# Two PSUM banks for the candidate, one for transposes, two first norms on ScalarE, and new orders in a fused GRU graph kernel

### Which function is being tuned?

```python
A = (adj != 0).astype(x.dtype)
h = jnp.maximum(_layernorm(x, axis=-1), 0.0)
for l in range(5):
    m = jnp.einsum('bnd,de->bne', h, weight[l])
    agg = jnp.einsum('bij,bid->bjd', A, m)
    h = _gru_cell(agg, h, w_ih, w_hh, b_ih, b_hh)
x = x + h * mask[..., None]
h = jnp.maximum(_layernorm(x, axis=-1), 0.0)
d = (jnp.sum(adj, axis=-1) + 1e-05) ** (-0.5)
y = jnp.einsum('bnm,bmo->bno', d[..., :, None] * adj * d[..., None, :], h @ weight1)
return x + y + bias

# _gru_cell: r = sigmoid(i_r + h_r); z = sigmoid(i_z + h_z)
#            n = tanh(i_n + r * h_n); return (1 - z) * n + z * h
```

### Which lines change?

The candidate (input part, tanh, product with 1 - z) no longer has a buffer in SBUF: all three steps work in place in PSUM, where units take turns in two banks. The next unit but one may write its bank only when h is formed (`h_done`) rather than when the sum is taken (`cand_done`). The transposes get by with one bank instead of two, so each waits for `t_lo` of the one before it, or for `u_lo_done` where the weights of a layer were put in that bank. The special banks of units 1 and 2 go. The first norm of graphs 2 and 3 is made on ScalarE as relu(scale * x + shift), with a small negation on VectorE and a small product on GpSimd for the shift. The lists of steps of TensorE, ScalarE, VectorE and GpSimd are written anew. The arithmetic on TensorE is the same but for the number of `warm_up` and `keep_up` products.

```diff
-        ps_r, ps_z, ps_hn, ps_in = bank("ps_r"), bank("ps_z"), bank("ps_hn"), bank("ps_in")
-        ps_t0, ps_t1, ps_p0, ps_p1 = bank("ps_t0"), bank("ps_t1"), bank("ps_p0"), bank("ps_p1")
-        t_bank = [(ps_t0, ps_t1)[k % 2] for k in range(UNITS)]
-        p_bank = [(ps_p0, ps_p1)[k % 2] for k in range(UNITS)]
-        t_bank[2], p_bank[1] = ps_t1, ps_p0
-        r_bank, hn_bank = [ps_r] * UNITS, [ps_hn] * UNITS
-        r_bank[1], hn_bank[1] = ps_t0, ps_p1
-        u_bank = [ps_in, ps_t1, ps_t1, ps_t1, ps_t1]
-        end_t, end_g, end_y = [ps_t0, ps_t1] * 2, [ps_p0, ps_p1] * 2, [ps_hn, ps_r, ps_in, ps_z]
+        ps_t, ps_r, ps_z, ps_hn = bank("ps_t"), bank("ps_r"), bank("ps_z"), bank("ps_hn")
+        ps_p, ps_in = [bank("ps_p0"), bank("ps_p1")], [bank("ps_in0"), bank("ps_in1")]
+        u_bank = [ps_in[0], ps_t, ps_t, ps_t, ps_t]
+        unite_after = [None, 3, 5, 9, 13]
+        end_t, end_g, end_y = [ps_t, ps_t, ps_in[0], ps_in[1]], ps_p * 2, [ps_hn, ps_r, ps_t, ps_z]
...
             def flip(k):
...
-                if 2 <= k <= 3:
-                    pe.wait_ge(t_lo, k)
-                if k == 4:
-                    pe.wait_ge(r_done, 2)
-                if k == 5:
-                    pe.wait_ge(u_lo_done, 2)
-                if k > 5:
-                    pe.wait_ge(t_lo, k - 1)
-                if k in (7, 11, 15):
-                    pe.wait_ge(u_lo_done, (k + 5) // 4)
+                if k - 1 in unite_after:
+                    pe.wait_ge(u_lo_done, unite_after.index(k - 1) + 1)
+                elif k:
+                    pe.wait_ge(t_lo, k)
...
             def new_p(k):
-                if k:
-                    pe.wait_ge(cand_done, k)
-                gate_p_hi(ps_in, 2, k, True)
-                gate_p_lo(ps_in, 2, k).then_inc(in_ready, 1)
+                if k >= 2:
+                    pe.wait_ge(h_done, k - 1)
+                gate_p_hi(ps_in[k % 2], 2, k, True)
+                gate_p_lo(ps_in[k % 2], 2, k).then_inc(in_ready, 1)
...
# ScalarE
+            def norm1(c):
+                act.wait_ge(shift1_done[c], 1)
+                for t in range(K):
+                    last = nc.scalar.activation(tile(h0[c], t), tile(xs[c], t), ACT.Relu,
+                                                bias=shift1[c][:, t:t + 1], scale=inv1[c][:, t:t + 1])
+                last.then_inc(h0_by_act[c], 1)
...
             def candidate(k):
                 act.wait_ge(cand_done, k + 1)
-                a = cand[graph(k)][:]
+                a = ps_in[k % 2][:, 0:N]
                 nc.scalar.activation(a, a, ACT.Tanh, bias=b_ih[:, 2:3]).then_inc(n_done, 1)
...
# VectorE
+            def negate_mean(c):
+                dve.wait_ge(norm1_by_dve[c], MOMENTS1)
+                nc.vector.tensor_scalar(minus_mean1[c][:], mv1[c][:, 0, :], -1.0, None, ALU.mult).then_inc(norm1_by_dve[c], 1)
...
             def add_in(k):
-                c = graph(k)
+                a = ps_in[k % 2][:, 0:N]
                 dve.wait_ge(in_ready, k + 1)
                 dve.wait_ge(rhn_done, k + 1)
-                nc.vector.tensor_tensor(cand[c][:], ps_in[:, 0:N], rhn[c][:], ALU.add).then_inc(cand_done, 1)
+                nc.vector.tensor_tensor(a, a, rhn[graph(k)][:], ALU.add).then_inc(cand_done, 1)
 
             def new_part(k):
-                c = graph(k)
+                a = ps_in[k % 2][:, 0:N]
                 dve.wait_ge(z_done, k + 1)
                 dve.wait_ge(n_done, k + 1)
-                nc.vector.scalar_tensor_tensor(cand[c][:], z_g[c][:], 1.0, cand[c][:], ALU.subtract,
-                                               ALU.mult).then_inc(zn_done, 1)
+                nc.vector.scalar_tensor_tensor(a, z_g[graph(k)][:], 1.0, a, ALU.subtract, ALU.mult).then_inc(zn_done, 1)
 
             def new_h(k):
...
-                nc.vector.tensor_tensor(h[c][:], zh[c][:], cand[c][:], ALU.subtract).then_inc(h_done, 1)
+                nc.vector.tensor_tensor(h[c][:], zh[c][:], ps_in[k % 2][:, 0:N], ALU.subtract).then_inc(h_done, 1)
...
# the VectorE list, its start
-            stats1(0); moments1(0); add_eps(0); stats1(1); norm1(0); moments1(1); add_eps(1); bias_rz()
-            stats1(2); t_low(0); moments1(2); norm1(1); add_eps(2); first_n_lo(0); edges(0); first_n_lo(1)
-            t_low(1); norm1(2); edges(1); u_low(0); p_low(0); stats1(3); t_low(2); moments1(3); first_n_lo(2)
-            add_eps(3); edges(2); p_low(1); edges(3); reset_h(0); norm1(3); add_in(0); reset_h(1); p_low(2)
+            stats1(0); moments1(0); add_eps(0); bias_rz(); norm1(0); stats1(1); moments1(1); stats1(2)
+            add_eps(1); t_low(0); moments1(2); first_n_lo(0); add_eps(2); edges(0); negate_mean(2); norm1(1)
+            edges(1); u_low(0); p_low(0); stats1(3); t_low(1); first_n_lo(1); moments1(3); add_eps(3); edges(2)
+            negate_mean(3); reset_h(0); p_low(1); t_low(2); first_n_lo(2); edges(3); reset_h(1); add_in(0)
...
# the TensorE list, its start and its end
-            warm_up(12); flip(0); warm_up(3); r_h(0); z_h(0); flip(1); hn(0); unite(0); gather_hi(0)
-            gather_lo(0); r_h(1); flip(2); hn(1); r_hi(0); r_lo(0); z_p(0); gather_hi(1); gather_lo(1); new_p(0)
-            z_h(1); r_h(2); r_hi(1); r_lo(1); z_p(1); gather_hi(2); gather_lo(2); hn(2); flip(3); z_h(2)
+            warm_up(12); flip(0); warm_up(4); z_h(0); r_h(0); warm_up(1); unite(0); gather_hi(0); gather_lo(0)
+            flip(1); hn(0); gather_hi(1); r_hi(0); r_lo(0); z_p(0); new_p(0); flip(2); gather_lo(1); r_h(1)
+            z_h(1); r_hi(1); gather_hi(2); hn(1); r_lo(1); z_p(1); new_p(1); flip(3); gather_lo(2); r_h(2)
...
-            z_p(18); flip_end(1); r_h(19); r_hi(19); r_lo(19); hn(19); z_h(19); z_p(19); new_p(19); flip_end(2)
-            conv_g(0); keep_up(1); conv_y(0); keep_up(1); flip_end(3); keep_up(2); conv_g(1); conv_g(2)
-            conv_y(1); conv_g(3); conv_y(2); conv_y(3)
+            flip_end(1); r_h(19); r_hi(19); r_lo(19); hn(19); z_h(19); new_p(19); z_p(19); flip_end(2)
+            keep_up(7); flip_end(3); conv_g(0); conv_g(1); conv_y(0); conv_g(2); conv_y(1); conv_g(3); conv_y(2)
+            conv_y(3)
```

More of the change, by code:

```diff
@@ L79, in build @@
         p_hi, p_lo = per(B, "p_hi", [P, N], F32R), per(B, "p_lo", [P, N], F32R)
-        r_g, z_g, rhn, zh, cand = (per(B, n, [P, N]) for n in ("r_g", "z_g", "rhn", "zh", "cand"))
+        r_g, z_g, rhn, zh = (per(B, n, [P, N]) for n in ("r_g", "z_g", "rhn", "zh"))
         x2, x3, t2, h2 = per(B, "x2_", [P, N]), per(B, "x3_", [P, N]), per(B, "t2_", [P, N]), per(B, "h2_", [P, N])
@@ L109, in build @@
                              "n_done", "h_hi_done"))
-        h2_by_act, g_done, y_scaled = (by_graph(n) for n in ("h2_by_act", "g_done", "y_scaled"))
+        h0_by_act, h2_by_act, g_done, y_scaled = (by_graph(n) for n in ("h0_by_act", "h2_by_act", "g_done", "y_scaled"))
         warm_ready, b_rz_done, u_lo_done, nlo_first, t_lo, p_lo_done, rhn_done, cand_done, zn_done, h_done = (
@@ L120, in build @@
                              "h_lo_done", "zh_done"))
-        inv1_done, inv2d_done, x3_done, y_by_pool = (
-            by_graph(n) for n in ("inv1_done", "inv2d_done", "x3_done", "y_by_pool"))
-        STATS1, MOMENTS1, VE1, H0 = K, 2 * K, 2 * K + 1, 2 * K + 2
+        inv1_done, shift1_done, inv2d_done, x3_done, y_by_pool = (
+            by_graph(n) for n in ("shift1_done", "inv1_done", "inv2d_done", "x3_done", "y_by_pool"))
+        BY_SCALAR = (2, 3)
+        STATS1, MOMENTS1, VE1, H0, MINUS_MEAN = K, 2 * K, 2 * K + 1, 2 * K + 2, 2 * K + 2
         X2, STATS2, MOMENTS2, VE2 = K, 2 * K, 3 * K, 3 * K + 1
@@ L177, in warm_up @@
                 for _ in range(count):
-                    nc.tensor.matmul(ps_p0[:, 0:P], warm[:], warm[:], start=True, stop=True)
+                    nc.tensor.matmul(ps_p[0][:, 0:P], warm[:], warm[:], start=True, stop=True)
             def keep_up(count):
@@ L199, in flip @@
                     pe.wait_ge(ident_done, 1)
-                    pe.wait_ge(norm1_by_dve[c], H0)
+                    if c in BY_SCALAR:
+                        pe.wait_ge(h0_by_act[c], 1)
+                    else:
+                        pe.wait_ge(norm1_by_dve[c], H0)
                 else:
                     pe.wait_ge(h_done, k - B + 1)
-                if 2 <= k <= 3:
+                if k - 1 in unite_after:
+                    pe.wait_ge(u_lo_done, unite_after.index(k - 1) + 1)
+                elif k:
                     pe.wait_ge(t_lo, k)
-                if k == 4:
-                    pe.wait_ge(r_done, 2)
-                if k == 5:
-                    pe.wait_ge(u_lo_done, 2)
-                if k > 5:
-                    pe.wait_ge(t_lo, k - 1)
-                if k in (7, 11, 15):
-                    pe.wait_ge(u_lo_done, (k + 5) // 4)
                 src = h[c] if layer(k) else h0[c]
                 for t in range(K):
-                    last = nc.tensor.transpose(tile(t_bank[k], t), tile(src, t), ident[:])
```

(105 more changed lines are left out.)

82 lines of the change are left out of this document (28 added, 54 removed).

### What does the profiler show before the change?

How to read it: one execution, slowest core, us unless ns; L and a number is a source line. 1 busy time by engine, 2 the same in 40 slices (tenths; PEclk the granted TensorE clock), 3 DMA queues, 4 the chain that set the end, 5 groups by cost and what they waited for, 6 DMA issues and landing times.

```text
span 87.5 us, 1882 instructions; the slowest of 8 cores (86.2 to 87.5 us)
## 1 busy us (share of the span) xinstructions
PE 77.2 (88%) x568; PEld 71.3 (82%) x568; DVE 70.2 (80%) x202; ACT 57.5 (66%) x159; POOL 45.3 (52%) x66
## 2 busy tenths in 40 slices
PE   5965999679879999999989999999999899986950
PEld 5954779588769899989979998997999799875840
DVE  0358999959998988946998786999869999999350
ACT  6023368858758896887777968984887476627810
POOL 3055633902752835660372662983592538984820
PEclk9999999999999999999999999999999999999998
DMA  1879998000000000000000000000000000000033
GB/s 40 117 252 273 319 313 275 32 11 0 0 0 4 0 0 7 0 0 0 0 4 0 7 0 0 0 4 0 0 7 0 0 0 0 0 0 0 0 122 125
DMA packets 2889, 4.19 MB, mean 48 GB/s; under 512 B 320, under 2 KB 1600, under 8 KB 2880
## 3 DMA queue, kind: packets, MB, share of 16 engines
q1 hardware_dynamic: 2880, 4.07, 16.0%
HBM read 3.55 MB, written 0.52 MB: 47 GB/s over the span
## 4 chain that ended last, share of the span: by engine, by line
PE 51%; DVE 24%; issue 12%; DMA 4%; ACT 4%; SPq 1%; DVEq 1%
PE ps_p L332 4%; PE ps_t L215 4%; DMA xs<-x 4%; PE ps_p L242 4%; DVE rhn L536 4%; DVE h L556 3%; PE ps_p L232 3%; DVE cand L549 3%; DVE cand L543 2%; PE ps_t L193 2%; DVE h L494 2%; DVE p_lo L529 2%; PE ps_hn L260 2%; PE ps_r L276 2%; PE ps_r L271 2%
## 5 line engine op out<-in xcount | busy, mean ns | idle before, releaser
L674 POOL TENSOR_TENSOR zh<-z_g,h 128x256 f32<-128x256 f32 x20 | 15.8, 788 | 18.6 <-ACT z_g L413 18.5
L667 POOL TENSOR_TENSOR h_lo<-h,h_hi 128x256 fp32r<-128x256 f32 x16 | 12.4, 779 | 6.3 <-ACT h_hi L401 6.3
L418 ACT ACTIVATE cand<-cand,wr 128x256 f32<-128x256 f32 x20 | 10.1, 507 | 4.9 <-DVE cand L543 4.9
L549 DVE SCALAR_TENSOR_TENSOR cand<-z_g,cand 128x256 f32<-128x256 f32 x20 | 11.1, 553 | 1.8 <-ACT cand L418 1.5
L413 ACT ACTIVATE z_g<-ps_z,b_rz 128x256 f32<-128x256 f32 x20 | 9.3, 467 | 3.7 <-PE ps_z L276 3.5
L543 DVE TENSOR_TENSOR cand<-ps_in,rhn 128x256 f32<-128x256 f32 x20 | 8.4, 418 | 3.4 <-PE ps_in L276 2.6
L556 DVE TENSOR_TENSOR h<-zh,cand 128x256 f32<-128x256 f32 x20 | 10.8, 539 | 0.1
L536 DVE SCALAR_TENSOR_TENSOR rhn<-ps_hn,wr,r_g 128x256 f32<-128x256 f32 x19 | 9.1, 476 | 1.6 <-PE ps_hn L262 0.8
L407 ACT ACTIVATE r_g<-ps_r,b_rz 128x256 f32<-128x256 f32 x19 | 8.9, 469 | 2.0 <-PE ps_r L276 1.6
L215 PE MATMUL ps_t<-ident,h 128*128 128x128 f32 x40 | 7.8, 278 | 2.7 <-DVE h L494 1.6
L397 ACT ACTIVATE p_hi<-ps_p 128x256 fp32r<-128x256 f32 x20 | 7.6, 382 | 1.7 <-PE ps_p L242 1.5
(11 more groups left out here) (125 smaller groups left out, 256.6 us busy)
## 6 DMA issues: line engine op xcount, KB each, us to landing
adjs<-adj SPq DMA_DIRECT2D x4, 256.0 KB, 6.4
adjts<-adj_t SPq DMA_DIRECT2D x4, 256.0 KB, 7.7
xs<-x SPq DMA_DIRECT2D x4, 128.0 KB, 3.9
out<-y SPq DMA_DIRECT2D x4, 128.0 KB, 2.4
wf<-w_first SPq DMA_DIRECT2D x1, 256.0 KB, 5.1
wm<-w_rest SPq DMA_DIRECT2D x1, 256.0 KB, 6.9
wt<-w_tail SPq DMA_DIRECT2D x1, 196.0 KB, 7.2
wr<-w_recur SPq DMA_DIRECT2D x1, 195.0 KB, 4.1
```

The source lines that it names most:

```text
L418: nc.scalar.activation(a, a, ACT.Tanh, bias=b_ih[:, 2:3]).then_inc(n_done, 1)
L549: nc.vector.scalar_tensor_tensor(cand[c][:], z_g[c][:], 1.0, cand[c][:], ALU.subtract, ALU.mult).then_inc(zn_done, 1)
L667: nc.gpsimd.tensor_tensor(h_lo[c][:], h[c][:], h_hi[c][:].bitcast(F32), ALU.subtract).then_inc(h_lo_done, 1)
L674: nc.gpsimd.tensor_tensor(zh[c][:], z_g[c][:], h[c][:], ALU.mult).then_inc(zh_done, 1)
```

### How fast was the old version?

| | before |
|---|---|
| time, median of 2 runs | 89.17 us (88.99 to 89.34) |
| time of the profiled execution | 89.24 us |
| its span, slowest core | 87.5 us (cores: 86.2 to 87.5 us) |
| TensorE matmul busy | 77.2 us (88%) |
| VectorE busy | 70.2 us (80%) |
| ScalarE busy | 57.5 us (66%) |
| GpSimd busy | 45.3 us (52%) |
| the chain that ended last, by engine | PE 51%, DVE 24%, issue 12%, DMA 4%, ACT 4% |
| granted TensorE clock, 8 cores | 0.996 to 1.0 |

### Faster or slower?

The kernel now needs 6.5% less time.

The changed kernel takes 83.09 us (median of 11 runs, 82.86 to 84.05) against 89.01 us of the kernel before (10 runs), a ratio of 0.9348 with a 95% interval of 0.9317 to 0.9378. That is 5.8 to 5.9 us less.

A forecast was written before the change was run, and what follows sets the result against it. TensorE was taken to set the pace from about 24 to 76 us, with VectorE nearly full early in the first layer. 89.2 - 0.3 - 1.2 - 0.3 + 0.4, written as 87.4, became 87.6 us; range 86.0 to 89.2 us.

The forecast's parts named there:

- the cheaper VectorE steps: Candidate products on VectorE: about 0.1 us less for each of 20, mostly off the path, counted as 0.3 us gained.
- that exception: Stretches where VectorE is full: the only place where the cheaper candidate products were expected to shorten the path, 0.3 us.
- The long product: Candidate product L549 on VectorE: median 426 ns, up to 1030 ns with all operands in SBUF; L543, reading PSUM, never above 426.
- The norms on ScalarE: First layer: two norms leave VectorE, 1.7 us net; of at most 1.69 us idle TensorE, 1.2 us counted as gained.
- Norm 0 ahead of the statistics of graph 1: Start of the kernel: norm 0 no longer waits behind those statistics, counted as 0.3 us gained.
- The single transpose bank: Each transpose waits for the low part of the one before: 0.4 us charged; the strongest counter-case was 2.4 us, giving 90.1 us.
- The end: End of the kernel: the first graph's convolution moves behind the last transposes, counted as nothing.

### Why was the prediction wrong?

The main cause of the measured 5.9 us is the candidate's place in PSUM together with the lists and banks that let it pay. Under the new lists that place is worth 3.5 us: with the candidate back in SBUF, and nothing else changed, the kernel took 86.8 us. The exchange of a transpose bank for a candidate bank, taken back on top of that, costs another 3.6 us (90.5 us, ratio 1.0145 against 0.9741). The two norms on ScalarE, taken back alone, are worth 1.5 us (85.0 us with them on VectorE). These shares belong to the new lists, and together they are more than the gain. Neither half brings a gain by itself: the new banks and places under the old lists took 94.7 us, and the new lists with the norms on ScalarE but the old banks and places 90.5 us, against 89.3 us of the kernel before, timed beside them.

- **The step that failed: the cheaper VectorE steps were put at 0.3 us, as off the path except where VectorE is full.** They are worth 3.5 us under the new lists. The prediction rested on three readings. First, their size: I allowed 0.1 us for each of 20 products, 2 us of VectorE, where the product lost 0.13 us and the step that forms h as much again, 5.2 us over 40 steps. That second step had the same two SBUF inputs, and its mean of 539 ns stood in the page before. Second, what it is worth where VectorE is full: that exception was the larger part and not the small one. With the candidate back in SBUF, the delay against the changed kernel is 2.36 us when unit 3 forms its h, about 28 us into the kernel, and 3.50 us at unit 19. Third, TensorE was taken to be full in the later layers because it was busy 9.93 of 10 us. A matmul of 256 columns has a record of 0.28 us, but in both kernels the median distance between two starts from 24 to 64 us is 0.118 us, so an idle time of up to some 0.16 us between two matmuls does not show in the busy time. The length of the records, from the view of `ps_in` of the changed kernel (least, median, most in ns):

```profile
L262 PE MATMUL ps_in<-p_hi,u_hi x20: 276/278/285, 12.8 to 68.9; 128*128 128x256 f32 x20
```

  The counts show the room that was left. Both kernels in four stretches (busy time and matmuls of TensorE, clock, DMA), first before, then after:

```profile
24.00:34.00 10.00, 9.41 (x74) 1.00 0.01 2
34.00:44.00 10.00, 10.00 (x83) 1.00 0.00 0
44.00:54.00 10.00, 9.59 (x77) 1.00 0.01 2
54.00:64.00 10.00, 9.89 (x81) 1.00 0.01 2
```

```profile
24.00:34.00 10.00, 10.00 (x85) 1.00 0.01 2
34.00:44.00 10.00, 10.00 (x83) 1.00 0.00 0
44.00:54.00 10.00, 10.00 (x84) 1.00 0.01 2
54.00:64.00 10.00, 10.00 (x87) 1.00 0.01 2
```

  Busy time rose by 1.12 us over the 40 us, the matmuls from 315 to 339 (one that crosses a border counts in both stretches); 24 more at 0.118 us are an estimated 2.8 us. The lead of the changed kernel grew by 2.7 us from unit 3 to unit 11 alone. The clock was 1.00 of full speed in all of them. Not all of this room is the candidate's: its place in PSUM gives 1.1 us of the 3.0 us by which the lead grows from unit 3 to unit 19, and nothing from unit 7 to unit 11 (2.50 and 2.48 us of delay without it). With the old banks on top, one for the candidate and two for the transposes, the delay grows by another 2.1 us from unit 3 to unit 19. The Trainium skill, "Perfetto Trace Analysis", section "Identifying the Most-Contended Engine", says that the matmul busy share does not tell how near TensorE is to its limit and points to the achieved arithmetic rate and the busy share of the weight loads instead. The trace agrees: from 24 to 64 us the weight loads were busy 37.0 us before and 39.3 us after.

- **The long product was rightly tied to operands in SBUF; what it takes besides was not named.** It happens beside a GpSimd step: 642 ns in the mean for the product where one covered over half of it, 420 ns where none did. With one input in PSUM it is 422 ns beside GpSimd too. The Trainium skill, "SBUF — State Buffer", section "Who interferes with whom", says that a VectorE instruction with two SBUF inputs contends with a GpSimd instruction that reads SBUF, and that one with at most one SBUF input does not, outside VectorE's two-port modes. For these steps the traces agree on both halves. That ScalarE's shorter tanh was not the payer was shown by the run in which the tanh read SBUF and took 480 ns: 83.3 us, no change. GpSimd's steps are longer too where the candidate is in SBUF (800 ns instead of 746 ns for z * h), and how much of the 3.5 us they pay is open.

- **The norms on ScalarE were put at 1.2 us; they measured 1.5 us** with the new lists. The mechanism was right for that setting: the gap of TensorE that ended at VectorE's product with the reset gate (`reset_h`), 1.14 us, is gone, and from 12 to 20 us TensorE has 63 matmuls instead of 53; with the norms back on VectorE a gap of 0.7 us at the same product returns. But the relief is not to be had without the lists: alone in the kernel before it cost 1.3 us (90.7 us), as ScalarE stood waiting for the shift.

- **Norm 0 ahead of the statistics of graph 1 was put at 0.3 us at the start.** The first gate product starts 0.32 us earlier in the median of the cores (7.85 us against 8.17 us). The size held. The reason was only half of it: in the traces of the slowest cores norm 0 itself also takes 0.60 us instead of 1.27 us, as it no longer runs beside a GpSimd product. The two causes were not separated.

- **The single transpose bank was charged with 0.4 us, and the second candidate bank was put at nothing.** In the changed kernel TensorE waits 0.3 us in all before a transpose, and for VectorE's norm, not for the bank. With the new banks and places under the old lists, TensorE waited 5.3 us before transposes for VectorE's low parts. So the charge is not a property of the bank but of the lists. The sum has no term for what the freed bank buys, and the exchange of the two banks measured 3.6 us in favour of the change.

- **The end was counted as nothing.** From the h of unit 19 to the end it took 9.83 us before and 9.60 us after, in medians. This held.

- **The sum does not add up.** 89.2 - 0.3 - 1.2 - 0.3 + 0.4 is 87.8 and not the 87.4 that was written; 87.4 is the sum without the charge for the bank. The slip is small beside the misses above.

What is open: how the 3.6 us of the exchange divide between the second candidate bank and the one transpose bank. With one candidate bank TensorE waited 2.9 us in 4 waits for that bank, which points to the candidate bank, but no run has it alone. Open too is how the 3.5 us divide between the longer VectorE and the longer GpSimd steps. Also the candidate's place alone in the kernel before was not tried; all eight banks are taken there. And the new lists with everything else old, the norms too, were not run.

### What carries over to other kernels?

Read whether TensorE is full from the number of matmuls in a stretch and the spacing of their starts, not from its busy time. Before calling a VectorE step cheap, look at its longest time and at what GpSimd did beside it, and give steps with two SBUF inputs one input in PSUM where a bank can be found. Banks, places and list order are one design here: test them together, as a part alone can look like a loss. Ask where a saving on one engine lands: with VectorE full in the first layer, most of it was won there.

### What did the runs show of the hardware that was not expected?

- Eight VectorE steps of the kernel before with both inputs in SBUF took 0.82 to 1.03 us instead of 0.42 us. Seven of them began 0.03 to 0.25 us after a GpSimd step, the eighth as one GpSimd step ended and the next began, and all ended 0.28 to 0.29 us after the GpSimd step that ran beside them. It works the other way too: where VectorE had begun first (25.72 us), the GpSimd product took 0.90 us instead of 0.74 us.
- Something like it shows in a step with one SBUF tensor input: half a first norm on VectorE (128x128) took 331 to 1018 ns before and 332 to 341 ns after. The four long ones (764 to 1018 ns) all ran beside a GpSimd product of two SBUF inputs and ended 0.08 to 0.09 us after it. No run isolates this.
- The tanh of 128x256 took 508 ns from SBUF to SBUF, 480 ns from SBUF to PSUM and 447 ns within PSUM.
- With VectorE relieved the first layer meets the loads: in the changed kernel VectorE waits 1.5 us for the adjacency of graph 1, and that load stands in the chain that ended last with 9%.
